# Three row picks per walk turn from exact 16-bit parts, in place of two picks from fp32 rows

**Profile.** One profiled execution on the slowest core, in us unless ns is written; L12 is line 12 of the kernel. 1 busy time (PEld: TensorE's weight loads), 2 busy tenths in 40 slices (PEclk: granted clock), 3 DMA queues, 4 the chain that ended last, 5 costly groups with the idle time before them and its releaser, 6 DMA issues. The chain is left out here.

```text
span 3062.5 us, 37463 instructions
## 1 busy us (share of the span) xinstructions
PE 2170.2 (71%) x9594; PEld 1648.3 (54%) x9595; DVE 1691.0 (55%) x3818; ACT 504.5 (16%) x1351; POOL 1904.4 (62%) x1977
## 2 busy tenths in 40 slices
PE   5547777557995644366666999999579898957484
PEld 3224554346994321133334777777457677746374
DVE  4546666463124545555553666666576666647534
ACT  3002111132223611011012000000210000005121
POOL 1777777633552067777775777777557777762373
PEclk8766888758997677666557999999889999977687
DMA  6666666525536266666664666666456666652246
GB/s 212 215 227 220 214 208 212 188 87 175 160 103 192 73 218 223 214 215 223 214 212 144 216 216 215 210 216 212 141 172 214 214 214 215 213 184 73 85 130 201
DMA packets 226900, 573.39 MB, mean 187 GB/s; under 512 B 52582, under 2 KB 118790, under 8 KB 226822
## 3 DMA queue, kind: packets, MB, share of 16 engines
q0 software_dynamic: 93504, 255.45, 28.1%
q1 hardware_dynamic: 130038, 313.78, 28.0%
q10 hardware_dynamic: 3280, 3.28, 0.3%
HBM read 308.21 MB, written 264.15 MB: 187 GB/s over the span
## 5 line engine op out<-in xcount | busy, mean ns | idle before, releaser
L758 DVE SCALAR_TENSOR_TENSOR walk_state<-walk_state,walk_mark,walk_ring 128x256 f32<-128x256 f32 x1600 | 775.3, 485 | 664.3 <-DMA walk_ring<-a,walk_idx 279.7
L726 POOL DMA_INDIRECT walk_ring<-a,walk_idx x768 | 745.7, 971 | 235.4 <-issue 166.7
L653 PE MATMUL bank<-graph_rows,walk_pick_hot 128*128 128x256 f32 x3200 | 745.6, 395 | 7.2 <-DVE walk_pick_hot L640 7.1
L653 PEld LDWEIGHTS bank<-graph_rows,walk_pick_hot 128*128 128x128 f32 x3200 | 630.7, 199 | 120.3 <-issue 17.2
L726 POOL DMA_INDIRECT walk_ring<-h,walk_idx x416 | 403.7, 970 | 248.1 <-DVE walk_state L772 121.6
L726 POOL DMA_INDIRECT walk_ring<-support,walk_idx x416 | 408.0, 981 | 187.1 <-issue 96.6
L640 DVE TENSOR_TENSOR walk_pick_hot<-bank,walk_node 128x3200 f32<-128x3200 f32 x64 | 223.0, 3484 | 1.4 <-PE bank L646 1.4
L1867 PE MATMUL bank<-experts_cols,experts_up_w 128*128 128x128 f32 x1472 | 193.3, 283 | 25.5 <-SPq L1827 15.1
L1940 DVE TENSOR_TENSOR experts_result<-bank,experts_down_b 128x256 f32<-128x256 f32 x120 | 51.0, 425 | 287.5 <-PE bank L1887 287.5
L1867 PEld LDWEIGHTS bank<-experts_cols,experts_up_w 128*128 128x128 f32 x1472 | 182.1, 199 | 28.2 <-issue 25.1
L1887 PE MATMUL bank<-experts_down_w,experts_hidden 128*128 128x256 f32 x736 | 183.3, 387 | 0.0
(11 more groups left out here) (401 smaller groups left out, 2889.5 us busy)
## 6 DMA issues: line engine op xcount, KB each, us to landing
state<-walk_state SPq DMA_DIRECT2D x128, 896.0 KB, 4.1
state<-walk_state SPq DMA_DIRECT2D x128, 768.0 KB
walk_mix_cols<-z_cols SPq DMA_DIRECT2D x20, 640.0 KB, 6.5
walk_ring<-a,walk_idx POOLq DMA_INDIRECT x768, 4.2
experts_up_w<-in_L_ffn_w SPq DMA_DIRECT2D x18, 512.0 KB
experts_down_w<-in_L_ffn_w SPq DMA_DIRECT2D x18, 512.0 KB, 4.7
walk_ring<-support,walk_idx POOLq DMA_INDIRECT x416, 4.3
walk_ring<-h,walk_idx POOLq DMA_INDIRECT x416, 4.3
```

What stands on the lines that cost most here:

```text
L653: last = pe.matmul(self.picked_bank(h), self.hot[:, h, t, :], self.rows[:, t, :], start=(t == 0), stop=(t == NT - 1))
L726: pool.indirect_dma_start(ring[:, j, :], None, table[:, :], bass.IndirectOffsetOnAxis(idx[:, h, j:j + 1], 0)).then_inc(arrived[j], 16)
L758: vec.scalar_tensor_tensor(out=state[:, j, :], in0=state[:, (j - 1) % RING, :], scalar=mark[:, h, j:j + 1], in1=row, op0=join, op1=merge). ...
```

**Starting point.**

| | us |
|---|---|
| kernel, median of 3 runs (lowest to highest) | 3062.34 (3060.48 to 3064.26) |
| the profiled execution, its own time | 3064.25 |
| its span in the profile | 3062.5 |
| second walk, about | 1671 to 2175 |
| update between the walks, about | 2175 to 2240 |
| third walk, about | 2240 to 2740 |

**Task.**

```python
def pool_max(h, src, dst):                       # N = 3125 nodes, rows of 256 fp32
    pooled = segment_max(h[src], dst, num_segments=N)
    return where(node has an edge, pooled, 0)
h1 = relu(e @ Wp1.T + bp1);  p1 = pool_max(h1)
x  = relu(concat([e, p1]) @ Wm1.T + bm1);  p2 = pool_max(x)      # second walk: pool_max(x)
y2 = relu(concat([x, p2]) @ Wm2.T + bm2)
x  = layernorm(y2 + x);                    p3 = pool_max(x)      # third walk
y3 = relu(concat([x, p3]) @ Wm3.T + bm3);  x = layernorm(y3 + x)
```

**Modification.** Steps 8, 17 and 25 of each turn are picked, so 23 are gathered and not 24. The picks no longer read fp32 rows: the two update stages also write each row as three bf16 parts whose sum is the row (a ScalarE copy, a VectorE subtraction, a copy, a subtraction, over 128 x 1280 for each of five groups). A pick is 75 bf16 products in place of 25 fp32 ones, the one-hot matrices are bf16, and there are three comparisons in a turn and not two. One bank takes all spread source numbers. TensorE flips an own tile ahead of a pick and multiplies it behind the pick.

```diff
+PICK_STEPS = (8, 17, 25)
+PICK_BANKS = (0, 1, 6)
...
+    def __init__(self, c, sb, name, parts, steps, picked_banks, spread):
+        self.c, self.parts, self.steps, self.picked_banks, self.spread_to = c, parts, steps, picked_banks, spread
+        self.K = len(steps)
         self.node = sb("node", [P, NT])
         self.node_i = sb("node_i", [P, NT], I32)
-        self.src = sb("pick_src", [P, self.halves])
-        self.diag = sb("pick_diag", [P, 2, P])
-        self.hot = sb("pick_hot", [P, 2, NT, P])
+        self.src = sb("pick_src", [P, (TURNS + 1) * self.K])
+        self.diag = sb("pick_diag", [P, self.K, P])
+        self.hot = sb("pick_hot", [P, self.K, NT, P], BF16)
         self.numbered, self.ready, self.diag_ready, self.spread, self.hot_ready, self.picked = c.sems(
             name, "numbered", "pick_ready", "diag_ready", "src_spread", "hot_ready", "picked")
@@ -618,44 +621,106 @@
         pool.iota(self.node_i[:, :], pattern=[[P, NT]], base=0, channel_multiplier=1).then_inc(self.numbered, 1)
     def prepare(self, vec):
         vec.wait_ge(self.numbered, 1)
         vec.tensor_copy(self.node[:, :], self.node_i[:, :]).then_inc(self.ready, 1)
-        vec.tensor_copy(self.src[:, :], self.c.src[:, 0:LANE].rearrange("p (m j) -> p m j", j=RING)[:, :, RING - 1]
-                        ).then_inc(self.ready, 1)
-        vec.wait_ge(self.ready, 2)
-    def spread_bank(self, h):
-        return self.c.bank[6 + h][:, 0:P]
-    def picked_bank(self, h):
-        return self.c.bank[h][:, 0:D]
-    def diagonal(self, vec, m, h):
-        vec.tensor_scalar(self.diag[:, h, :], self.c.ident[:, :], self.src[:, bass.ds(m, 1)], None, ALU.mult
+        by_turn = self.c.src[:, :].rearrange("p (i n) -> p i n", n=TURN)
+        for s, n in enumerate(self.steps):
+            vec.tensor_copy(self.src[:, :].rearrange("p (i s) -> p i s", s=self.K)[:, :, s], by_turn[:, :, n]
+                            ).then_inc(self.ready, 1)
+        vec.wait_ge(self.ready, 1 + self.K)
+        for s in range(self.K):
+            self.diagonal(vec, s, s)
+        for s, n in enumerate(self.steps):
+            if n + 3 < TURN:
+                self.compare(vec, s, s)
+    def slot(self, n):
+        return self.steps.index(n) if n in self.steps else None
+    def beside(self, vec, i, n):
+        for s, at in enumerate(self.steps):
+            if n == (at + 3) % TURN:
+                self.compare(vec, i * self.K + (s + (self.K if at + 3 < TURN else 0)), s)
+            if n == at - 4:
+                self.diagonal(vec, i * self.K + (s + self.K), s)
+    def picked_bank(self, s):
+        return self.picked_banks[s]
+    def diagonal(self, vec, m, s):
+        vec.tensor_scalar(self.diag[:, s, :], self.c.ident[:, :], self.src[:, bass.ds(m, 1)], None, ALU.mult
                           ).then_inc(self.diag_ready, 1)
-    def compare(self, vec, m, h):
+    def compare(self, vec, m, s):
         vec.wait_ge(self.spread, m + 1)
-        vec.tensor_tensor(self.hot[:, h, :, :], self.spread_bank(h).unsqueeze(1).to_broadcast([P, NT, P]),
+        vec.tensor_tensor(self.hot[:, s, :, :], self.spread_to.unsqueeze(1).to_broadcast([P, NT, P]),
                           self.node[:, :].unsqueeze(2).to_broadcast([P, NT, P]), ALU.is_equal
                           ).then_inc(self.hot_ready, 1)
-    def spread_src(self, pe, m, h):
+    def spread_src(self, pe, m, s):
         pe.wait_ge(self.diag_ready, m + 1)
-        pe.matmul(self.spread_bank(h), self.c.ones[:, :], self.diag[:, h, :], start=True, stop=True
+        if not (isinstance(m, int) and m == 0):
+            pe.wait_ge(self.hot_ready, m)
+        pe.matmul(self.spread_to, self.c.ones[:, :], self.diag[:, s, :], start=True, stop=True
                   ).then_inc(self.spread, 1)
-    def pick(self, pe, m, h, walked, steps):
-        pe.wait_ge(self.hot_ready, m + 1)
-        pe.wait_ge(walked, steps)
-        for t in range(NT):
-            last = pe.matmul(self.picked_bank(h), self.hot[:, h, t, :], self.rows[:, t, :], start=(t == 0),
-                             stop=(t == NT - 1))
-        last.then_inc(self.picked, 1)
-def edge_walk(c, name, table, reduce, work=None, rows=None):
+    def open(self, pe):
+        for s in range(self.K):
+            self.spread_src(pe, s, s)
+    def pick(self, pe, i, s, walked, credit, first=0, end=NT):
+        if first == 0:
+            pe.wait_ge(self.hot_ready, i * self.K + (s + 1))
+            pe.wait_ge(walked, i * TURN + max(1, self.steps[s] + 1 + credit - TURN))
+        for t in range(first, end):
+            for part in range(3):
+                last = pe.matmul(self.picked_bank(s), self.hot[:, s, t, :], self.parts[:, t, part, :],
+                                 start=(t == 0 and part == 0), stop=(t == NT - 1 and part == 2))
+        if end == NT:
+            last.then_inc(self.picked, 1)
+            self.spread_src(pe, i * self.K + (s + self.K), s)
+class SplitRows:
+    def __init__(self, c, sb, name, rows, parts):
+        self.rows, self.parts = rows, parts
+        self.left = sb(f"{name}_left", [P, 2, J, D])
+        self.high_ready, self.left_ready, self.mid_ready, self.low_ready = c.sems(
+            name, "high_ready", "left_ready", "mid_ready", "low_ready")
+    def part(self, g, n):
+        return self.parts[:, rows_of(g), n, :]
+    def high(self, act, g):
+        act.copy(self.part(g, 0), self.rows[:, rows_of(g), :]).then_inc(self.high_ready, 1)
+    def rest(self, vec, g):
+        vec.wait_ge(self.high_ready, g + 1)
+        if g >= 2:
+            vec.wait_ge(self.low_ready, g - 1)
+        vec.tensor_tensor(self.left[:, g % 2, :, :], self.rows[:, rows_of(g), :], self.part(g, 0), ALU.subtract
+                          ).then_inc(self.left_ready, 1)
+    def mid(self, act, g):
+        act.wait_ge(self.left_ready, g + 1)
+        act.copy(self.part(g, 1), self.left[:, g % 2, :, :]).then_inc(self.mid_ready, 1)
+    def low(self, vec, g):
+        vec.wait_ge(self.mid_ready, g + 1)
+        vec.tensor_tensor(self.part(g, 2), self.left[:, g % 2, :, :], self.part(g, 1), ALU.subtract
+                          ).then_inc(self.low_ready, 1)
+def edge_walk(c, name, table, reduce, work=None, parts=None):
...
-        gathered = RING - 1 if picks else RING
+        picks = None
+        if parts is not None:
+            picks = RowPicks(c, sb, name, parts, PICK_STEPS, [c.bank[b][:, 0:D] for b in PICK_BANKS],
+                             c.bank[7][:, 0:P])
+        gathered = [n for n in range(TURN) if not picks or picks.slot(n) is None]
...
-                    for j in range(gathered):
+                    for j in range(RING):
                         if j % 2 == 0:
                             pool.wait_ge(walked, i * TURN + (h * RING + min(j + 2, RING) + 1))
                             pool.sem_inc(turn_go, 1)
+                        if h * RING + j not in gathered:
+                            continue
                         pool.indirect_dma_start(ring[:, j, :], None, table[:, :],
                                                 bass.IndirectOffsetOnAxis(idx[:, h, j:j + 1], 0)
...
-                        if j < gathered:
-                            vec.wait_ge(arrived[j], i * 32 + (h + 1) * 16)
+                        if n in gathered:
+                            vec.wait_ge(arrived[j], arrivals(i, n))
                             row = ring[:, j, :]
                         else:
-                            vec.wait_ge(picks.picked, i * 2 + (h + 1))
-                            row = picks.picked_bank(h)
-                        vec.wait_ge(walked, i * TURN + (h * RING + j + CREDIT))
+                            vec.wait_ge(picks.picked, i * picks.K + (picks.slot(n) + 1))
+                            row = picks.picked_bank(picks.slot(n))
+                        vec.wait_ge(walked, i * TURN + (n + CREDIT))
                         vec.scalar_tensor_tensor(out=state[:, j, :], in0=state[:, (j - 1) % RING, :],
                                                  scalar=mark[:, h, j:j + 1], in1=row,
                                                  op0=join, op1=merge).then_inc(walked, 1)
-                        if picks and j == 2 and (ahead or h == 0):
-                            picks.compare(vec, i * 2 + (h + 1), 1 - h)
-                        if picks and j == 8 and ahead:
-                            picks.diagonal(vec, i * 2 + (h + 2), h)
-                        piece(h * RING + j)
+                        if picks:
+                            picks.beside(vec, i, n)
+                        piece(n)
...
-                    for h in range(2):
-                        pick_half(i + r, h, True)
-                        if 2 * r + h < J:
-                            w.tile(pe, g, 2 * r + h)
+                    for s in range(picks.K):
+                        j, odd = divmod(r * picks.K + s, 2)
+                        own = odd == 0 and j < J
+                        if own:
```

(97 more changed lines are left out.)

**Predicted.** GpSimd's issue of gathers was taken to bound the walks, with TensorE next and about level; 32 us saved in 32 turns less 10 us for updates and walk starts gave 22 us net, so 3040 us, range 3010 to 3095 us.

**Effect.** The kernel needs nearly the same time, 0.48% less.

| | before, us | changed, us |
|---|---|---|
| median of 6 runs (lowest to highest) | 3061.41 (3058.43 to 3064.26) | 3045.21 (3042.40 to 3052.11) |
| the profiled execution, its own time | 3064.25 | 3047.57 |
| its span | 3062.5 | 3045.8 |

The ratio is 0.9952, with a 95% interval of 0.9941 to 0.9963: the kernel became 16 us faster, where 22 us were forecast.

A forecast was written before the change was run, and what follows sets the result against it.

The forecast's parts named there:

- GpSimd's issue of gathers: Walks: gathers set the pace at 1.25 us each, 30.0 us a turn with 24, floor 28.75 us with 23.
- 30.3 measured by steps: Walk turn before the change, as the prediction took it; set against 29.3 us forecast after it.
- TensorE as the next bound: Walk turn: picks, spreads and own tiles sum to 28.9 us on TensorE, level with the gathers' floor.
- 8.1 us a pick: Walks: 75 bf16 products of 0.108 us each on TensorE, three picks 24.4 us a turn.
- its rival: Walks: bf16 products issue at 130 ns or reduced clock, TensorE over 33 us a turn, near 3150 us; slower 0.25.
- the rest: TensorE's walk turn besides picks: spreads about 0.7 us and own tiles 3.8 us.
- the 23.7 us forecast: VectorE's work in a walk turn with a third comparison: 20.2 us + 3.5.
- 29.3 us a turn: Walks: turn time forecast after the change, against 30.3 before, saving 32 us in 32 turns.
- 32 us less 2 us for the longer start: Both walks: 32 us saved over 32 turns, some 2 us lost to one more comparison ahead of each walk.
- 3 us of tail: Updates: the last group's four split passes stand behind its rows, partly under its store, costing about 3 us.
- 5 us for ten more VectorE passes: Layer-norm update: VectorE, busy 45.6 of 65 us, takes ten more passes, costing about 5 us.

**Why the prediction was right, and which term was too small.**

The main cause of the 16 us: in each of the two walks GpSimd issues 368 gathers and not 384, one every 1.275 us in the second walk as before and 1.286 in the third, which makes the walks 17.2 and 16.0 us shorter; the two updates, which now split the rows, give 21.2 us of that back. With two picks a turn instead of three, still from bf16 parts, the 24th gather of each turn returned and the walks took 493.8 and 495.8 us (493.0 and 494.0 before the change), the whole kernel 3085.06 us. So it is the gather taken away that pays, not the cheaper pick. Walks and updates make 12.0 of the 16.7 us between the two traces; the other 4.7 us lie elsewhere and have no cause shown.

**The pace of the walk.** The prediction said that GpSimd's issue of gathers bounds the walk, at 0.95 and 0.30 us each, 1.25 us. The bound holds. The gap between two gathers is 0.30 us throughout, but some gathers take longer than 0.95 us, and the mean is 1.275 us from start to start. So a turn (26 steps, 16 turns a walk) takes 24 x 1.275 = 30.6 us before the change. The prediction's "30.3 measured by steps" is a little under what the trace gives: from its first to its last step the second walk took 487.6 us, 30.5 us a turn.

**TensorE as the next bound.** The prediction summed TensorE's work in a turn to 28.9 us, with 8.1 us a pick, and expected the full clock. The pick took 8.35 us (75 products, 111 ns each) and the clock was 1.00; its rival, products at 130 ns or at a reduced clock and a time near 3150 us, did not come. Early in the second walk picked steps repeated every 85.9 us for three turns (starts at 1697.12, 1782.99 and 1868.87 us), 28.6 us a turn, so TensorE needs no more than that. The sum came out, with picks a little dearer (25.1 us and not 24.4) and the rest cheaper (3.6 us and not 4.5). VectorE's work came out too: 81% of a turn of 29.2 us are the 23.7 us forecast.

The 8.1 us rest in part on luck. The prediction took the mean of 434 ns as the duration of a product of 512 columns at 1.2 GHz and divided it by four. No product took about 434 ns:

```profile
L1487 PE MATMUL bank<-keep,ident x31: 379/379/631, 614.8 to 622.7; 128*128 128x512 bf16 x31
```

The first seven records take 564 to 631 ns and the other 24 take 379 or 380, and each overlaps the next: 31 of them fill 8.3 us. From 619 to 623 us, at a clock of 1.00, the products start 216 ns apart. Half of that, 108 ns, is also what the prediction got from a mean of two kinds of records.

The walk was put at 29.3 us a turn, level for gathers and TensorE, without a word on which of the two holds it. By its steps a turn took 29.2 us in the second walk and 29.3 in the third, and 23 gathers of 1.275 us are 29.3 us. Taking a third of the products out of the picks left the kernel at 3047.75 us and the walks at 475.8 and 477.5 us, so over the whole walk the gathers hold it. TensorE did hold its first six turns. The first step came 4.6 us later than before, with one more comparison ahead of it, while the gathers started on time. Until 1870 us VectorE's steps waited for picks and hardly for gathers, at the 28.6 us a turn above; behind that they waited mostly for gathers. The waits from 1686 to 1870 us, and then from 1870 to 2150 us (us, times, longest):

```profile
DVE walk_state L835 <- PE bank L682: 24.2, 15, 3.6
...
DVE walk_state L835 <- DMA walk_ring<-a,walk_idx: 0.2, 1, 0.2
```
```profile
DVE walk_state L835 <- DMA walk_ring<-a,walk_idx: 29.9, 29, 2.7
...
DVE walk_state L835 <- PE bank L682: 11.6, 11, 1.8
```

Three fp32 picks, 3 x 10.96 = 32.9 us, would have been over a turn of gathers by themselves; that is worked out and was not run. So that the bf16 parts are needed for a third pick is argued and not shown.

The Trainium skill, in "TensorE: Matmul & The Clock Gate", section "Wait — 56ns, not 53.3ns?", puts back-to-back products at the full clock at their columns over 2.4 GHz plus about 2.5 ns, from which 109 ns for 256 columns is an estimate. The trace's 111 ns agrees. The Trainium skill, in "FP8 and Floating Point Precision", section "TensorE Precision Notes", says that a true fp32 product takes four passes through the array. The trace agrees: 10.96 us / 25 = 438 ns against 111 ns.

**The walks' sum.** 32 us less 2 us for the longer start were forecast, 33.2 us were measured, but the terms are others. The gathers gave up 20.4 us in the second walk and 17.1 in the third, 37.5 us, where the prediction had 1.0 us a turn, 32 us. Of them 3.2 and 1.1 us were lost, and not at the start but behind the last gather: in the second walk the last step starts 6.7 us after the last issue, and 3.5 us before the change. A comparison of 3.48 us for a turn that never comes stands there at 2146.03 us. So 30 and 33.2 us lie this close in part by luck. The third walk's gathers took 1.286 us each from start to start; the gaps were 0.30 us there too, so the gathers themselves took longer, and why is open.

**The updates, the term that was too small.** The prediction gave the split 3 us of tail in both updates and 5 us for ten more VectorE passes in the layer-norm one, 8 us in all; the updates grew by 7.2 and 14.0 us. Two runs isolate it: the split alone, added to the kernel before, cost 17.2 us (12 to 23), and leaving it out of the layer-norm update alone brought 13.4 us back. What was mis-sized is the reading of "VectorE busy 45.6 of 65 us" as room for most of ten passes, 14.8 us of work at 5 us of time. Before the change VectorE waited 12.3 us for the first product of that update, at 2183.68 us, and from there to the end of its last rows at 2234.6 us 44.5 of 50.9 us were work. Of the 19.4 idle us in the 65 us window that the prediction read, 8.7 lie ahead of that first product, when the rows to split don't exist yet, and over 4 behind the last rows. Only 6.4 us lay between, and the passes did not fill them: 8.8 us lay there in the changed kernel. VectorE's first add, then the first and the last group's rows of that update, before the change (L2688) and after it (L2763):

```profile
2183.68 0.42 DVE L2668 TENSOR_TENSOR update_y<-bank,graph_own 128x256 f32<-128x256 f32 x1 [12.34 <-PE bank L2542]
...
2202.86 1.48 DVE L2688 TENSOR_TENSOR graph_rows<-update_y,update_offset 128x1280 f32<-128x1280 f32 x1
...
2233.12 1.49 DVE L2688 TENSOR_TENSOR graph_rows<-update_y,update_offset 128x1280 f32<-128x1280 f32 x1
```
```profile
2192.38 1.49 DVE L2763 TENSOR_TENSOR graph_rows<-update_y,update_offset 128x1280 f32<-128x1280 f32 x1
```

The last group's rows of the changed kernel start at 2233.36 us (below). So from the first group's rows to the last group's were 30.3 us before the change and 41.0 us after it, 10.7 us more; seven VectorE passes of 1.48 us, 10.4 us, stand between. Without the split in that update the distance is 30.3 us again:

```profile
2189.69 1.48 DVE L2763 TENSOR_TENSOR graph_rows<-update_y,update_offset 128x1280 f32<-128x1280 f32 x1
...
2219.94 1.49 DVE L2763 TENSOR_TENSOR graph_rows<-update_y,update_offset 128x1280 f32<-128x1280 f32 x1
```

Another 1.1 us of the 14.0 lies ahead of the first group's rows, where no pass stands: these came 28.3 us after the first fetch and 27.2 before the change. The kernel without the split in that update shows 28.3 us too, so this is not the passes' cost.

The rest is the tail, seen at the end of the changed layer-norm update, in its timeline: the last rows are written at 2233.36 to 2234.85 us, and the last group's four passes (two copies on ScalarE, two subtractions on VectorE) follow one another, each waiting for the one before. The pass at 2234.77 us is of the group before.

```profile
2233.36 1.49 DVE L2763 TENSOR_TENSOR graph_rows<-update_y,update_offset 128x1280 f32<-128x1280 f32 x1
2234.77 1.48 DVE L719 TENSOR_TENSOR graph_parts<-update_update_left,graph_parts 128x1280 bf16<-128x1280 f32 x1
...
2234.89 1.26 ACT L704 CAST graph_parts<-graph_rows 128x1280 bf16<-128x1280 f32 x1 [1.93 <-DVE graph_rows L2763]
2236.18 1.49 DVE L710 TENSOR_TENSOR update_update_left<-graph_rows,graph_parts 128x1280 f32<-128x1280 f32 x1
2237.70 1.26 ACT L715 CAST graph_parts<-update_update_left 128x1280 bf16<-128x1280 f32 x1 [1.56 <-DVE update_update_left L710]
2238.99 1.49 DVE L719 TENSOR_TENSOR graph_parts<-update_update_left,graph_parts 128x1280 bf16<-128x1280 f32 x1 [1.32 <-ACT graph_parts L715]
...
2241.36 0.15 POOL L621 IOTA walk_node_i<- 128x25 int32 x1 [43.24 <-POOLq L109]
```

From the end of the rows to the next block are 6.5 us, and 4.3 us before the change, when only the store stood there: the tail grew by 2.2 us here. In the first update it grew by 4.6 us (8.8 against 4.2), and the rows came 2.6 us later; what delayed them was not isolated. So the tails took 6.8 us of the 21.2, where 3 us were forecast, and the stages ahead of the last rows 14.4 us, 11.8 of them in the layer-norm update, where 5 us were forecast.

**What to carry to other kernels.**

When one engine issues a fixed-cost transfer per step, count the transfers: taking one of 24 away was worth 16 to 17 of the 20.4 us that its issue cost in a walk, and TensorE, which took the work over, stayed just under the new pace. Before work is put on an engine with idle time, look at where in the stage the idle time lies: waiting for the first input is no room for work that needs the outputs. A wait shown in the trace is a loss only if no other wait would take its place; shortening the producer tells it. Here the waits for picks fell from 35.8 to 8.7 us, those for gathers grew from 30.1 to 57.9, and the time stayed.

**What the runs showed of the hardware.**

In these traces TensorE's busy share is a poor measure of its spare room. With a third of the picks' products taken out, it fell only from 99% to 79%, and the granted clock of that stretch fell from 1.00 to 0.90. At the full clock the shorter picks alone (5.62 us and not 8.35, three in a turn of 29.2 us) would have made it about 71%, an estimate from these numbers. Window and timeline with two parts in place of three:

```profile
1800.00:1900.00 100.00, 78.70 (x585) 63.08 (x582) 78.59 (x120) 5.69 (x16) 75.92 (x80) 0.90 0.63 215
```
```profile
1903.31 0.79 PE L667 MATMUL bank<-walk_pick_diag,ones 128*128 128x128 f32 x2 [5.77 <-DVE walk_pick_diag L654]
...
1906.89 7.65 PE L682 MATMUL bank<-graph_parts,walk_pick_hot 128*128 128x256 bf16 x50
...
1914.83 5.62 PE L682 MATMUL bank<-graph_parts,walk_pick_hot 128*128 128x256 bf16 x50
```
```profile
1906.89:1914.54 7.65, 7.65 (x53) 6.10 (x53) 6.08 (x8) 0.68 (x2) 5.82 (x7) 0.73 0.65 220
1914.83:1920.45 5.62, 5.62 (x52) 4.79 (x49) 5.11 (x7) 0.37 (x1) 4.12 (x5) 1.00 0.69 233
```

After TensorE had waited 5.77 us and done one tile of the next update's product, the 50 products took 7.65 us, at a granted clock of 0.73, and in the next pick, without such a wait ahead of it, 5.62 us at 1.00. So part of the time given back to TensorE went to the lower of its two clock levels (1.2 GHz), and the work added to it came cheaper than the busy share said: before the change it was 93% busy at 0.93, with the third pick 99% at the full clock.
